# Laying the expert results out by the token's lower and higher expert, and loading ten images' lower rows during the last expert

**Profile.** One profiled execution on the slowest core, in us unless ns is written; L12 is line 12 of the kernel. 1 busy time (PEld: TensorE's weight loads), 2 busy tenths in 40 slices (PEclk: granted clock), 3 DMA queues, 4 the chain that ended last, 5 costly groups with the idle time before them and its releaser, 6 DMA issues.

```text
span 905.6 us, 16845 instructions
## 1 busy us (share of the span) xinstructions
PE 724.5 (80%) x4193; PEld 666.2 (74%) x4193; DVE 658.5 (73%) x2136; ACT 534.7 (59%) x1195; POOL 560.8 (62%) x552
## 2 busy tenths in 40 slices
PE   5677767777767640599999999999999999997454
PEld 4566556665655530599999999999999999997343
DVE  3588898887878664377777777777777777776465
ACT  3556555655645422477777777787777777775000
POOL 1037777777777777776766767667766666677000
PEclk9888998888989865699999999999999999999555
DMA  6044645345342321523225253252525322251898
GB/s 208 32 155 130 217 121 171 108 139 169 85 164 77 125 91 57 168 87 114 87 74 169 77 163 88 76 166 78 167 79 167 117 85 77 85 174 46 341 424 354
DMA packets 53335, 124.78 MB, mean 138 GB/s; under 512 B 13081, under 2 KB 29250, under 8 KB 51234
## 3 DMA queue, kind: packets, MB, share of 16 engines
q1 hardware_dynamic: 29858, 77.09, 26.6%
q0 software_dynamic: 17088, 35.55, 10.8%
q10 hardware_dynamic: 6336, 11.54, 3.5%
HBM read 65.35 MB, written 58.79 MB: 137 GB/s over the span
## 4 chain that ended last, share of the span: by engine, by line
PE 55%; POOL 18%; DVE 9%; DMA 8%; issue 8%; ACT 3%; SPq 0%; POOLq 0%; DVEq 0%; ACTq 0%
POOL rows L1181 17%; PE pR L420 7%; PE pM L425 7%; PE pM L426 7%; PE pM L427 7%; DMA images<-outs 6%; PE pT L425 4%; PE pT L427 4%; PE pX L425 4%; PE pT L426 4%; PE pX L426 4%; PE pX L427 4%; DVE stats L799 2%; PE pM L445 1%; DMA xg<-rows 1%
## 5 line engine op out<-in xcount | busy, mean ns | idle before, releaser
L1201 POOL DMA_INDIRECT outs<-y_tm,orow x276 | 308.8, 1119 | 143.9 <-DVE y_tm L1106 77.2
L1181 POOL DMA_INDIRECT rows<-f_tm,slot x256 | 248.2, 969 | 133.1 <-issue 79.3
L1078 DVE TENSOR_TENSOR hl<-t_cm,hh 128x768 fp32r<-128x768 f32 x184 | 176.7, 960 | 49.5 <-ACT hh L741 46.2
L425 PE MATMUL pM<-hh,weights 128*128 128x384 f32 x368 | 128.2, 348 | 0.0
L426 PE MATMUL pM<-hl,weights 128*128 128x384 f32 x368 | 124.4, 338 | 0.0
L427 PE MATMUL pM<-hh,weights 128*128 128x384 f32 x368 | 124.2, 338 | 0.0
L731 ACT ACTIVATE t_cm<-pT,cols 128x384 f32<-128x384 f32 x184 | 96.9, 577 | 38.8 <-PE pT L427 38.8
L731 ACT ACTIVATE t_cm<-pX,cols 128x384 f32<-128x384 f32 x184 | 97.1, 572 | 0.0
L741 ACT ACTIVATE hh<-t_cm 128x768 fp32r<-128x768 f32 x92 | 77.9, 847 | 30.5 <-PE pM L427 24.8
L1066 DVE TENSOR_TENSOR xl<-pR,xh 128x384 fp32r<-128x384 f32 x92 | 51.2, 557 | 33.5 <-ACT xh L722 33.0
L746 ACT ACTIVATE y_cm<-pM,cols 128x384 f32<-128x384 f32 x92 | 53.6, 582 | 30.0 <-PE pM L427 30.0
(11 more groups left out here) (190 smaller groups left out, 1545.0 us busy)
## 6 DMA issues: line engine op xcount, KB each, us to landing
xg<-rows SPq DMA_DIRECT2D x92, 198.0 KB
images<-in_x SPq DMA_DIRECT2D x32, 512.0 KB, 4.2
images<-outs SPq DMA_DIRECT2D x10, 1024.0 KB, 20.4
x2d<-images SPq DMA_DIRECT2D x16, 512.0 KB, 4.9
images<-x2d SPq DMA_DIRECT2D x16, 512.0 KB, 7.1
out<-images ACTq DMA_DIRECT2D x16, 512.0 KB, 10.9
rows<-z SPq DMA_DIRECT2D x16, 396.0 KB, 3.3
z<-outs SPq DMA_DIRECT2D x6, 1024.0 KB, 18.8
```

The source lines that it names most:

```text
L425: pe.matmul(dst, ah, bh, start=start, stop=False)
L1078: ve.tensor_tensor(hl[half][:, :], h[half][:, 0:HALF * TILE], hh[half][:, :].bitcast(F32), ALU.subtract)\
L1181: po.indirect_dma_start(rows[:, :], bass.IndirectOffsetOnAxis(ap=slot[par][:, k, s:s + 1], axis=0), f_tm[par][:, s, :], None).then_inc(row ...
L1201: po.indirect_dma_start(outs[:, :], bass.IndirectOffsetOnAxis(ap=orow[j][:, s:s + 1], axis=0), y_tm[j][:, s, :], None).then_inc(outs_sent[ ...
```

**Starting point.**

| | before |
|---|---|
| median of 3 executions | 908.22 us |
| the profiled execution | 907.34 us |
| its span in the profile | 905.6 us |
| TensorE busy | 724.5 us (80%) |
| VectorE busy | 658.5 us (73%) |
| ScalarE busy | 534.7 us (59%) |
| GpSimd busy | 560.8 us (62%) |
| mean granted TensorE clock | 0.888 of full speed |

**Reference program.**

```python
def _L0_ffn_ref(x, Wg, bg, W1, b1, W2, b2):        # 16384 tokens x 128, E = 8, hidden 512
    gate_logits = xf @ Wg + bg
    top_w, top_i = jax.lax.top_k(gate_logits, TOP_K)        # TOP_K = 2
    top_w = jax.nn.softmax(top_w, axis=-1)
    w_dense = jnp.sum(jax.nn.one_hot(top_i, E, dtype=xf.dtype) * top_w[..., None], axis=1)
    out = jnp.zeros_like(xf)
    for e in range(E):
        h = jax.nn.gelu(xf @ W1[e] + b1[e], approximate=False)
        out = out + w_dense[:, e:e + 1] * (h @ W2[e] + b2[e])
    return out.reshape(B, L, D)
...
x = x + _L0_conv_ref(_ln_c(x), ...)
t = _to_tokens(x)
t = t + _L0_ffn_ref(_ln_t(t), ...)
x = _from_tokens(t, x)
```

**Patch.**

`outs` is laid out in two halves: row t for the result of the token's lower expert, row ALL + t for that of its higher expert. The tokens' marks get a fifth column, `COL_HIGH`, the smaller of the two picks, so a row of `rows` has 133 numbers instead of 132; one small VectorE operation for each image computes it. The row number travels as t / ALL, one is added if the present expert is the token's higher one, and the product with ALL is the row.

In phase 3 an image has two loads of 512 KB, its lower and its higher rows. Lower rows have ten buffers (the four halves of `z` and six images' places over the weights of experts 4 to 6), higher rows four (two places over expert 7's weights, and the two `f_tm`). SyncE issues the lower loads of images 0 to 9 after its last load of rows in phase 2, as soon as the scatters of experts 0 to 6 have landed. After the last scatter it issues the higher loads; from the fifth on each waits for the sum of four images before, and is followed, for six images, by a lower load that waits for the transposes of the image whose buffer it takes. The sum is made in place in the lower buffer, and the transposes read it there.

```diff
--- before.py
+++ after.py
@@ -51,8 +51,9 @@
 MOST = -(-ALL // PAIR)
 
 
-COL_ROW, COL_GATE2, COL_DGATE, COL_PICK = range(C, C + 4)
-ROW = C + 4
+COL_ROW, COL_GATE2, COL_DGATE, COL_PICK, COL_HIGH = range(C, C + 5)
+ROW = C + 5
+AHEAD = 10
 HALF = BLOCKS // 2
 UNITS = 4
 ACT_HI = (True, False, True, False)
@@ -89,11 +90,11 @@
 SS_SCALE = 2.0 ** 16
 CONSTS = 16 * (6 + HEADS)
 NEWTON_STEPS = 2
-POOL_CONSTS = 12
+POOL_CONSTS = 14
 COPIES = 11
 SPAN = C + E
 PAD = SUBS // 2
-TOP_STEPS, GATE_STEPS, MARK_STEPS, FOLD_STEPS = 16, 10, 3, 5
+TOP_STEPS, GATE_STEPS, MARK_STEPS, FOLD_STEPS = 17, 10, 3, 5
 
 
 def build(nc, x, ln_gamma, ln_beta, W_qkv, temperature, W_out, b_out, Wg, bg, W1, b1, W2, b2, out, rows, outs, x2d):
@@ -179,14 +180,17 @@
         hh, hl = sb2("hh", [P, HALF * TILE], F32R), sb2("hl", [P, HALF * TILE], F32R)
         y_cm = sb2("y_cm", [P, TILE])
         y_tm = sb2("y_tm", [P, SUBT, C])
-        mark = sb("mark", [P, 2 * SUBT, 4])
+        mark = sb("mark", [P, 2 * SUBT, ROW - C])
         orowf, wpart, wrow = (sb(n, [P, 2 * SUBT]) for n in ("orowf", "wpart", "wrow"))
         orow = sb2("orow", [P, SUBT], U32)
 
         z = sb2("z", [P, SUBS, TOP, C])
-        z_all = z + [images[:, n:n + 2, :].rearrange("p n (s k c) -> p (n s) k c", k=TOP, c=C) for n in range(IMAGES, BUFFERS + E * W_IMAGES, 2)]
+        halves_of = lambda t: [t[:, i * TOKENS:(i + 1) * TOKENS] for i in range(2)]
+        slots = [half for t in z for half in halves_of(t[:, :, :, :].rearrange("p s k c -> p (s k c)"))]
+        slots += [images[:, n, :] for n in range(IMAGES, BUFFERS + E * W_IMAGES)]
+        low = slots[0:AHEAD]
+        high = slots[AHEAD:] + [flat_rows[:, 0:TOKENS] for flat_rows in (t[:, :, :].rearrange("p s r -> p (s r)") for t in f_tm)]
         image = lambda n: images[:, bass.ds(n, 1), :].rearrange("p n t -> p (n t)")
-        zsum = [t[:, :, 0:C] for t in f_tm]
 
         stage = [t[:, :, :, :].rearrange("p s k c -> p (s k c)")[:, 0:2 * HID] for t in z]
         fill = z[1][:, :, :, :].rearrange("p s k c -> p (s k c)")[:, 0:2 * SUBT * ROW].rearrange("p (s r) -> p s r", r=ROW)
@@ -222,7 +226,8 @@
         sem2 = lambda name: [sem(f"{name}{i}") for i in range(2)]
         x_loaded, xr_loaded, x2_stored, w_staged, xg_loaded, outs_sent = map(
             sem2, ("x_loaded", "xr_loaded", "x2_stored", "w_staged", "xg_loaded", "outs_sent"))
-        z_loaded = [sem(f"z_loaded{i}") for i in range(len(z_all))]
+        low_loaded = [sem(f"low_loaded{i}") for i in range(len(low))]
+        high_loaded = [sem(f"high_loaded{i}") for i in range(len(high))]
         x2_back, result_stored = sem("x2_back"), sem2("result_stored")
         rows_sent = [sem2(f"rows_sent{par}_") for par in range(2)]
         filled = [sem(f"filled{e}") for e in range(E)]
@@ -372,7 +377,7 @@
                     for n in BACK[next_e]:
                         load_x2(n)
 
-            sp.wait_ge(S["fill_ready"], 2)
+            sp.wait_ge(S["fill_ready"], 3)
             lasts = last_turns(sp)
             for e in range(2):
                 fill_up(e)
@@ -394,20 +399,31 @@
             all_pairs = phase2(sp, lasts, turn)
 
 
-            outs_v = outs[0:TOP * ALL, :].rearrange("(n p s k) c -> n p (s k c)", s=SUBS, p=P, k=TOP)
-
-            def load_z(n):
-                b = n % len(z_all)
-                sp.dma_start(z_all[b][:, :, :, :].rearrange("p s k c -> p (s k c)"), outs_v[n]).then_inc(z_loaded[b], 16)
+            outs_v = outs[0:TOP * ALL, :].rearrange("(k n p s) c -> k n p (s c)", s=SUBS, p=P, k=TOP)
+
+            def load_low(n):
+                b = n % len(low)
+                sp.dma_start(low[b], outs_v[0, n]).then_inc(low_loaded[b], 16)
+
+            def load_high(n):
+                b = n % len(high)
+                sp.dma_start(high[b], outs_v[1, n]).then_inc(high_loaded[b], 16)
 
             for e in range(E):
                 sp.wait_ge(filled[e], 16 * LEAST)
             for j in range(2):
+                sp.wait_ge(outs_sent[j], lasts[E - 2] * (16 * SUBT) + (16 * SUBT + 16))
+            for n in range(AHEAD):
+                load_low(n)
+            for j in range(2):
                 sp.wait_ge(outs_sent[j], all_pairs * (16 * SUBT) + 16)
             for n in range(IMAGES):
-                if n >= len(z_all):
-                    sp.wait_ge(S["z_added"], n - len(z_all) + 3)
-                load_z(n)
+                if n >= len(high):
+                    sp.wait_ge(S["z_added"], n - len(high) + 3)
+                load_high(n)
+                if len(high) <= n < len(high) + IMAGES - AHEAD:
+                    sp.wait_ge(S["z_turned"], n - len(high) + 3)
+                    load_low(n - len(high) + AHEAD)
             for par in range(2):
                 sp.wait_ge(result_stored[par], 16 * IMAGES // 2)
 
@@ -598,7 +614,7 @@
             def result_turn(n, par):
                 pe.wait_ge(S["result_ready"], n + 1)
                 pe.wait_ge(S["z_added"], n + 3)
-                turn_all(pZ[par], lambda s: zsum[par][:, s, :], SUBS, S["z_turned"])
+                turn_all(pZ[par], lambda s: low[n % len(low)][:, sub_of(s)], SUBS, S["z_turned"])
 
             pe.sem_inc(S["z_turned"], 2)
             phase3(pe, result_turn)
@@ -945,6 +961,7 @@
                 step("top_steps", ve.scalar_tensor_tensor(lg2p, oh1, -3.0e38, lgp, ALU.mult, ALU.add))
                 after_step("top_steps", n, TOP_STEPS)
                 first_largest(n, par, lg2p, top2[par][:, :], pick2[par][:, :], oh2)
+                step("top_steps", ve.tensor_tensor(f_tm[par][:, :, COL_HIGH], f_tm[par][:, :, COL_PICK], pick2[par][:, :], ALU.min))
                 ve.tensor_tensor(dtop[par][:, :], top2[par][:, :], top1[par][:, :], ALU.subtract).then_inc(S["dtop_ready"], 1)
                 step("top_steps", ve.tensor_tensor(ohs[par][:, PAD:PAD + SUBS, :], oh1, oh2, ALU.add))
                 for into, out_of, by in ((ohs2[par][:, PAD:PAD + SUBS, :], ohs[par], 1), (ohs4[par][:, PAD:PAD + SUBS, :], ohs2[par], 2),
@@ -957,7 +974,7 @@
                 ft = f_tm[par]
                 Step.at = 0
                 now = lambda: after_step("gate_steps", n, GATE_STEPS)
-                step("gate_steps", ve.tensor_scalar(ft[:, :, COL_ROW], ft[:, :, COL_ROW], 2.0 * TOP * TOKENS, None, ALU.add))
+                step("gate_steps", ve.tensor_scalar(ft[:, :, COL_ROW], ft[:, :, COL_ROW], 2.0 * TOKENS / ALL, None, ALU.add))
                 ve.wait_ge(S["etop_ready"], n + 1)
                 step("gate_steps", ve.tensor_scalar(den[par][:, :], etop[par][:, :], 1.0, None, ALU.add))
                 now()
@@ -1092,7 +1109,7 @@
                 ve.wait_ge(S["y_scaled"], g * 2 + 1)
                 ve.scalar_tensor_tensor(wpart[:, :], m(COL_PICK), float(E - e), m(COL_DGATE), ALU.is_equal, ALU.mult)\
                   .then_inc(S["mark_steps"], 1)
-                ve.scalar_tensor_tensor(orowf[:, :], m(COL_PICK), float(E - e), m(COL_ROW), ALU.is_equal, ALU.add)\
+                ve.scalar_tensor_tensor(orowf[:, :], m(COL_HIGH), float(E - e), m(COL_ROW), ALU.is_equal, ALU.add)\
                   .then_inc(S["mark_steps"], 1)
                 ve.wait_ge(S["mark_steps"], g * MARK_STEPS + 2)
                 ve.tensor_tensor(wrow[:, :], wpart[:, :], m(COL_GATE2), ALU.add).then_inc(S["mark_steps"], 1)
@@ -1101,7 +1118,7 @@
                 of = slice(j * SUBT, (j + 1) * SUBT)
                 ve.wait_ge(S["mark_steps"], g * MARK_STEPS + MARK_STEPS)
                 ve.wait_ge(outs_sent[j], g * (16 * SUBT) + 16)
-                ve.tensor_copy(orow[j][:, :], orowf[:, of]).then_inc(S["orow_ready"], 1)
+                ve.tensor_scalar(orow[j][:, :], orowf[:, of], float(ALL), None, ALU.mult).then_inc(S["orow_ready"], 1)
                 ve.wait_ge(S["y_turned"], g * 2 + (j + 3))
                 ve.tensor_tensor(y_tm[j][:, :, :], pY.rearrange("p (s c) -> p s c", c=C), over_last(wrow[:, of], C), ALU.mult)\
                   .then_inc(S["y_scaled"], 1)
@@ -1148,11 +1165,10 @@
 
 
             def z_add(n, par):
-                b = n % len(z_all)
-                ve.wait_ge(z_loaded[b], n // len(z_all) * 16 + 16)
-                ve.wait_ge(S["z_turned"], n + 1)
-                zk = z_all[b]
-                ve.tensor_tensor(zsum[par], zk[:, :, 0, :], zk[:, :, 1, :], ALU.add).then_inc(S["z_added"], 1)
+                lo_rows, hi_rows = low[n % len(low)], high[n % len(high)]
+                ve.wait_ge(low_loaded[n % len(low)], n // len(low) * 16 + 16)
+                ve.wait_ge(high_loaded[n % len(high)], n // len(high) * 16 + 16)
+                ve.tensor_tensor(lo_rows, lo_rows, hi_rows, ALU.add).then_inc(S["z_added"], 1)
 
             def result(n, par):
                 ve.wait_ge(S["z_turned"], n + 3)
@@ -1191,6 +1207,8 @@
                 po.wait_ge(S["fill_ready"], 1)
                 po.iota(fill[:, :, COL_ROW], [[1, 2 * SUBT]], base=TOP * ALL, channel_multiplier=2 * SUBT,
                         allow_small_or_imprecise_dtypes=True).then_inc(S["fill_ready"], 1)
```

(8 more changed lines are left out.)

**Effect.** The edit saved 0.83% of the run time.

The changed kernel takes 901.3 us (median of 4 executions, 899.62 to 902.78) against 908.59 us for the kernel before (4 executions, 907.56 to 910.3): ratio 0.9917, 95% interval 0.9894 to 0.9941. That is 7.3 us less. The profiled execution lasted 902.78 us, its span is 901.0 us.

A forecast was written before the change was run, and what follows sets the result against it. Phase 3 was taken as bounded by DMA. The terms -12.2 + 2 - 1 + 0.5 + 0.5 were written as about -10.5 us, taking 908.2 us to 897.7 us; it predicted 897.5 us, range 893.5 to 902.5 us.

The forecast's parts named there:

- the last phase is bounded by DMA: Phase 3: an image moves 1.57 MB, 3.68 us at 428 GB/s, matching the 3.70 us between sums; VectorE's two operations take 2.45 us.
- 12.2 us for the bytes: Phase 3: ten lower loads, 5.24 MB, leave the phase, saving 12.2 us at 428 GB/s.
- 2 us for having only four buffers for higher rows: Phase 3: loads wait for sums, so later images step nearer 2.8 us than 2.45 us; some six images give back 2 us.
- 1 us for an earlier first sum: Start of phase 3: the first sum waits for 0.5 MB and comes about 1 us sooner.
- 0.5 us for delayed turns: End of phase 2: early loads behind the last load of rows delay the turns by at most 0.5 us.
- the later images step by 2.8 us: Later images of phase 3: two pieces each, but loads wait for sums with four higher-row buffers, so the period is nearer 2.8 us.
- Below 0.5 us for the longer rows and the added operation: The added operation in phase 1 and the 1% longer rows together cost below 0.5 us.

**Why the prediction was right, and where its sum was off.**

The change made the kernel 7.3 us faster, 901.3 us instead of 908.6 us (ratio 0.9917, 0.9894 to 0.9941). The prediction was 897.5 us with a range of 893.5 to 902.5 us, so it had the direction and its range held the time, but it promised over 10 us.

**The main cause: bytes taken out of a phase that DMA sets the pace of.** The prediction read from the trace that the last phase is bounded by DMA: image after image took 3.70 us, the time of 1.57 MB at 428 GB/s, though VectorE needed 2.45 us. Loading ten images' lower rows, 5.24 MB, during the last expert's turns makes that phase shorter. This was shown by undoing it: with the early loads alone put back behind the last scatter the kernel took 911.7 us, 10.4 us more than the changed one, and its last phase 66.7 us instead of 56.2 us. VectorE's waits for rows grew by 10.8 us. Smaller pieces and sums in place gave nothing: without the early loads the changed kernel is slower than before (ratio 1.0028, 1.0013 to 1.0043). The Trainium skill, page "DMA: Bandwidth & Descriptors", section "Where 436 GB/s comes from", puts the ceiling of the 16 ports at 435 GB/s; the trace agrees, with 418 to 428 GB/s where DMA is full. The Trainium skill, in the same section, also says that transfers between HBM and SBUF are bound at about 358 GB/s; these ran at 418 to 428 GB/s with one core at work, and the measurement decides.

**What the early loads were to give: 10.7 us by the prediction's terms, 10.4 us came.** Four of its terms hang on the early loads: 12.2 us for the bytes, less 2 us for having only four buffers for higher rows, 1 us for an earlier first sum, less 0.5 us for delayed turns. All four go when the loads are put back, and together they came out close. That it was so close was in part luck. In the profiles both parts fell short: the last phase was 10.5 us shorter (the first three terms make 11.2 us), and the turns were delayed by 1.3 us and not by 0.5 us, which makes 9.2 us; from there to 10.4 us it is the spread of executions.

**The first sum came 1.4 us sooner, not 1 us.** It began 3.6 us after the first load of the last phase (844.83 to 848.43 us), against 5.0 us before (840.26 to 845.24 us) and 4.9 us with the loads put back.

**Four buffers giving back 2 us: the mechanism was not as predicted.** The prediction had loads wait for sums, so that the later images step by 2.8 us. Loads did wait for sums, but the images stepped otherwise: three in the middle by about 5 us, waiting for rows with DMA full at 421 GB/s, and the last five by 2.27 us, with VectorE the limit. With six buffers instead of four the kernel took 901.8 us, so no gain. With the last six lower loads issued just before they are due, instead of six images sooner, the last phase lasted 56.0 us, the same again, with the waits at other images. Where DMA was off its full rate is read from the profile: from 850 to 860 us (325 GB/s, VectorE busy for 8.90 of 10 us) and from 880 us on (373 GB/s, VectorE busy for 9.55 of 10 us, and then 276 GB/s). With six buffers the first stretch was fuller (385 GB/s) and the end emptier (254 GB/s). So four buffers did hold DMA back early in the phase, and most of what six gave there was lost at the end (a last phase of 55.2 us instead of 56.2 us in the profiles). That DMA and VectorE took turns as the limit is how these profiles read; no run made VectorE faster to show it.

**The early loads' delay to the turns: 0.5 us at most was expected, 1.3 us measured.** TensorE had no gap from 815 to 825 us, as expected. But one scatter of 128 rows took 5.41 us to land while DMA was full; VectorE had to wait for its buffer, and GpSimd stood idle for 3.03 us and then ran almost without a gap to the end. From the first of the last four loads of gathered rows to the first load of the last phase it was 43.1 us, against 41.7 to 41.9 us in five kernels without early loads; in two other kernels with them it was 43.5 and 43.9 us. DMA was full until about 833 us. The Trainium skill, page "DMA: Bandwidth & Descriptors", section "Issuing engines are not separate DMA queues", says that DMAs of all issuing engines share the same 16 DMA engines and interleave; the trace agrees with the 5.41 us, against 2.2 us for the last scatter with DMA nearly idle.

**Below 0.5 us for the longer rows and the added operation: this was the largest miss.** The whole change without its early loads costs 2.5 us (ratio 1.0028). Two parts of it were found. Rows of 133 numbers instead of 132 alone cost 1.3 us (ratio 1.0014, 1.0005 to 1.0024), and with the small VectorE operation added it was the same (1.0016); why the rows cost it stays open. The other part the prediction put at nothing: the new last phase, without its early loads, lasts 66.7 us, against 65.1 to 65.5 us in four kernels with the old one, so 1.2 to 1.6 us more. The phases ahead of it vary more from execution to execution: all four kernels with the new layout began the last phase later in their profiles (844.8 to 848.5 us, against 840.3 us before), and the spread of single executions is a good part of this.

**The sum itself.** The prediction's terms add up to 10.2 us (12.2 - 2 + 1 - 0.5 - 0.5), where it wrote about 10.5 us. Against the 7.3 us measured, 2.0 us of the difference are the rest of the change (2.5 us instead of 0.5 us), 0.3 us the early loads and 0.3 us the slip in adding; the last 0.6 us are within the spread.

**What to carry to other kernels.**

Where a last phase runs at the full DMA rate, count its bytes, and move those that are ready early into a stretch where DMA idles; two more buffers and another order of the loads changed nothing that could be told here. Price the move by the next limit too: VectorE's 2.27 us for each image was close behind, and where it took over DMA fell to 325 to 373 GB/s. Price what the moved loads hold up: small scatters waited behind them, and it cost 1.3 us. And look at what a new layout costs all the way through: the rest of the change cost 2.5 us, a quarter of what the early loads gave.

**What the runs showed of the hardware.**

- A scatter of 128 rows of 512 B landed 5.41 us after its issue with ten loads of 512 KB under way (410 GB/s from 822 to 828 us), and 2.23 us after it with DMA nearly idle.
- From 880 to 890 us the DMA share was 0.99 at 373 GB/s, from 870 to 880 us 1.03 at 421 GB/s: a share near 1 doesn't mean the full rate.
- VectorE's 128x1024 additions with a record of 1.22 us each followed each other at 1.13 us (891.06, 892.19, 893.32 us), so two of them take 2.27 us and not the 2.45 us that the sum of the records gave.
